# Column maxima spread by a turn of one broadcast column, and foreign edges left out of the joint pass's gathers

## What was changed

In both passes the diagonal and the matmul with ones go; TensorE instead transposes a matrix that is the column of maxima broadcast along its free axis, with the identity as the other operand. In the joint pass a new function `marks` computes for each edge its offset within the tile and whether its destination lies in the group of 32, and adds 8192 to the source index where it does not (from tile 2 on; for tiles 0 and 1 it adds 0). The gathers of tile h wait for the marks of tile h, and from tile 2 on they check the index against the last row of the table and leave such rows out. Marks of tiles 0 and 1 run at the start of the pass, those of tile t + 2 behind the shift of tile t. The offset, which `edge_logits` computed, is now double buffered and comes from `marks`.

```diff
                 def column_max(u):
                     dve.wait_ge(zt_full, u + 1)
                     if u:
-                        dve.wait_ge(dg_done, u)
+                        dve.wait_ge(mrow_full, u)
                     dve.tensor_reduce(mcol[:, :], zbank[:, 0:P], AX.X, ALU.max).then_inc(mcol_done, 1)
-                    dve.wait_ge(mcol_done, u + 1)
-                    if u:
-                        dve.wait_ge(mrow_full, u)
-                    dve.tensor_scalar(dg[:, :], keep["ident"][:, :], mcol[:, 0:1], None, ALU.mult).then_inc(dg_done, 1)
...
                 def edge_spread(u):
-                    pe.wait_ge(dg_done, u + 1)
-                    pe.matmul(zbank[:, P:2 * P], ones[:, :], dg[:, :], start=True, stop=True).then_inc(mrow_full, 1)
+                    pe.wait_ge(mcol_done, u + 1)
+                    pe.transpose(zbank[:, P:2 * P], mcol[:, 0:1].to_broadcast([P, P]), keep["ident"][:, :]).then_inc(mrow_full, 1)
...
                 def gathers(h):
-                    pool.wait_ge(e_in[h % 4], 16 * GR * (h // 4 + 1))
+                    pool.wait_ge(pick_done, h + 1)
                     pool.sem_inc(gather_go, 1)
...
                         for k in range(GR):
-                            pool.indirect_dma_start(rows[:, place(h, c) + k, :], None, tab,
-                                                    bass.IndirectOffsetOnAxis(ap=e[h % 4][:, 0, k * SLOTS + c:k * SLOTS + c + 1], axis=0)).then_inc(rows_in[h % 2], 16)
+                            at = bass.IndirectOffsetOnAxis(ap=e[h % 4][:, 0, k * SLOTS + c:k * SLOTS + c + 1], axis=0)
+                            if h < 2:
+                                pool.indirect_dma_start(rows[:, place(h, c) + k, :], None, tab, at).then_inc(rows_in[h % 2], 16)
+                            else:
+                                pool.indirect_dma_start(rows[:, place(h, c) + k, :], None, tab, at,
+                                                        bounds_check=bound, oob_is_err=False).then_inc(rows_in[h % 2], 16)
...
+                def marks(h):
+
+                    dve.wait_ge(e_in[h % 4], 16 * GR * (h // 4 + 1))
+                    if h >= 2:
+                        dve.wait_ge(other_done, h - 1)
+                    dve.tensor_scalar(rel[h % 2][:, :, :], e[h % 4][:, 1, :].rearrange("p (k c) -> p c k", k=GR), -float(h * P), None,
+                                      ALU.add).then_inc(rel_done, 1)
+                    dve.wait_ge(rel_done, h + 1)
+                    if h:
+                        dve.wait_ge(pick_done, h)
+                    if h >= 2:
+                        dve.wait_ge(zt_full, h - 1)
+                    far = zmax[:, 0:S].rearrange("p (c k) -> p c k", k=GR)
+                    src = e[h % 4][:, 0, :].rearrange("p (k c) -> p c k", k=GR)
+                    dve.scalar_tensor_tensor(out=far, in0=rel[h % 2][:, :, :], scalar=-0.5 * (TW - 1),
+                                             in1=ramp[:, 0:P:TW].unsqueeze(1).to_broadcast([P, SLOTS, GR]), op0=ALU.add,
+                                             op1=ALU.subtract).then_inc(cen_done, 1)
+                    dve.wait_ge(cen_done, h + 1)
+                    dve.tensor_tensor(far, far, far, ALU.mult).then_inc(sqr_done, 1)
+                    dve.wait_ge(sqr_done, h + 1)
+                    dve.tensor_scalar(far, far, 0.25 * TW * TW, float(FAR) if h >= 2 else 0.0, ALU.is_gt,
+                                      ALU.mult).then_inc(far_done, 1)
+                    dve.wait_ge(far_done, h + 1)
+                    dve.tensor_tensor(src, src, far, ALU.add).then_inc(pick_done, 1)
+
                 def edge_logits(h):
...
-                    dve.wait_ge(e_in[h % 4], 16 * GR * (h // 4 + 1))
-                    if h:
-                        dve.wait_ge(z1_done, h)
-                    dve.tensor_scalar(rel[:, :, :], e[h % 4][:, 1, :].rearrange("p (k c) -> p c k", k=GR), -float(h * P), None,
-                                      ALU.add).then_inc(rel_done, 1)
...
                 qt_low(0)
                 qt_low(1)
+                if merged:
+                    marks(0)
                 for g in range(6):
                     maxima(0, g)
+                if merged:
+                    marks(1)
...
                         if merged and t < NT and g == 5:
                             edge_shift(t)
+                        if merged and t + 2 < NT and g == 5:
+                            marks(t + 2)
```

More of the change, by code:

```diff
@@ L758, in mix_keys @@
         dsum, kd = s.sb("dsum", [P, HEADS]), s.sb2("kd", [P, HEADS])
-        rmax, dgm, top = s.sb("rmax", [P, 1]), s.sb("dgm", [P, P]), s.sb("top", [P, 1])
+        rmax, top = s.sb("rmax", [P, 1]), s.sb("top", [P, 1])
         run, neg, alpha = s.sb2("run", [P, 1]), s.sb("neg", [P, 1]), s.sb2("alpha", [P, 1])
@@ L765, in mix_keys @@
         (ones_set, acc_set, vsum_set, run_set, gemm_full, kc_done, vc_done, kt_full, kth_done, ktl_done, sq_done, dsum_done, kd_done,
-         dash_full, mx_done, nr_done, exp_done, rmax_done, dgm_done, top_full, top_done, run_done, neg_done, rd_done, sc_done,
+         dash_full, mx_done, nr_done, exp_done, rmax_done, top_full, top_done, run_done, neg_done, rd_done, sc_done,
          alpha_done, vs_done, vsum_done, cx_full, acc_done, eps_full, eps_done) = (s.sem(n) for n in (
              "ones_set", "acc_set", "vsum_set", "run_set", "gemm_full", "kc_done", "vc_done", "kt_full", "kth_done", "ktl_done",
-             "sq_done", "dsum_done", "kd_done", "dash_full", "mx_done", "nr_done", "exp_done", "rmax_done", "dgm_done",
+             "sq_done", "dsum_done", "kd_done", "dash_full", "mx_done", "nr_done", "exp_done", "rmax_done",
              "top_full", "top_done", "run_done", "neg_done", "rd_done", "sc_done", "alpha_done", "vs_done", "vsum_done",
@@ L779, in mix_keys @@
             wt, zmax = s.sb2("wt", [P, 2, P]), s.sb("zmax", [P, P])
-            mcol, dg, den, rden = s.sb("mcol", [P, 1]), s.sb("dg", [P, P]), s.sb("den", [P, 1]), s.sb("rden", [P, 1])
+            mcol, den, rden = s.sb("mcol", [P, 1]), s.sb("den", [P, 1]), s.sb("rden", [P, 1])
             outb = s.sb("outb", [P, D])
@@ L784, in mix_keys @@
             (gather_go, ef_done, ids_full, rel_done, cen_done, sqr_done, far_done, pick_done, other_done, pen_done, z1_part,
-             z2_done, z3_done, zmax_done, zt_full, mcol_done, dg_done, mrow_full, shift_done, wt_done, num_full, den_done,
+             z2_done, z3_done, zmax_done, zt_full, mcol_done, mrow_full, shift_done, wt_done, num_full, den_done,
              rden_done, out_done) = (s.sem(n) for n in (
                  "gather_go", "ef_done", "ids_full", "rel_done", "cen_done", "sqr_done", "far_done", "pick_done", "other_done",
-                 "pen_done", "z1_part", "z2_done", "z3_done", "zmax_done", "zt_full", "mcol_done", "dg_done", "mrow_full",
+                 "pen_done", "z1_part", "z2_done", "z3_done", "zmax_done", "zt_full", "mcol_done", "mrow_full",
                  "shift_done", "wt_done", "num_full", "den_done", "rden_done", "out_done"))
@@ L1087, in row_max @@
                     if t:
-                        dve.wait_ge(dgm_done, t)
+                        dve.wait_ge(top_full, t)
                     dve.tensor_reduce(rmax[:, :], r[:, :], AX.X, ALU.max).then_inc(rmax_done, 1)
-                    dve.wait_ge(rmax_done, t + 1)
-                    if t:
-                        dve.wait_ge(top_full, t)
                     if t == NT - 1:
+                        dve.wait_ge(rmax_done, t + 1)
                         dve.wait_ge(c_in, 16 * (3 if merged else 1))
                         dve.tensor_tensor(rmax[:, :], rmax[:, :], pad[:, :], ALU.add).then_inc(rmax_done, 1)
-                        dve.wait_ge(rmax_done, t + 2)
-                    dve.tensor_scalar(dgm[:, :], keep["ident"][:, :], rmax[:, 0:1], None, ALU.mult).then_inc(dgm_done, 1)
                 def running_max(t):
@@ L1342, in spread_max @@
                 def spread_max(t):
-                    pe.wait_ge(dgm_done, t + 1)
+                    pe.wait_ge(rmax_done, t + 1 if t < NT - 1 else t + 2)
                     if t:
@@ L1347, in spread_max @@
                         pe.wait_ge(pick_done, min(t + 3, NT) if t else 2)
-                    pe.matmul(cx[:, 0:P], ones[:, :], dgm[:, :], start=True, stop=True).then_inc(top_full, 1)
+                    pe.transpose(cx[:, 0:P], rmax[:, 0:1].to_broadcast([P, P]), keep["ident"][:, :]).then_inc(top_full, 1)
                 def index_turns(t):
@@ L2028, in mix_out @@
         if merged:
-            ramp, ones = s.sb("ramp", [P, P]), s.sb("ones", [P, P])
+            ramp = s.sb("ramp", [P, P])
             e = [s.sb(f"e{b}", [P, 2, S], I32) for b in range(4)]
@@ L2032, in mix_out @@
             ald, own = s.sb2("ald", [P, P]), s.sb2("own", [P, TROW2])
-            rel = s.sb("rel", [P, SLOTS, GR])
+            rel = s.sb2("rel", [P, SLOTS, GR])
             wt = s.sb2("wt", [P, SLOTS, GR, TW])
```

(29 more changed lines are left out.)

## What the kernel has to compute

```python
def _gat_layer(x, src, dst, W, a_src, a_dst, bias, concat):
    # 53125 edges sorted by dst, 3125 nodes
    h = (x @ W).reshape(N, H, C)
    e = leaky_relu(al_s[src] + al_d[dst], 0.2)
    m = segment_max(e, dst, num_segments=N)
    ex = exp(e - m[dst])
    denom = segment_sum(ex, dst, num_segments=N)
    alpha = ex / (denom[dst] + 1e-16)
    return segment_sum(h[src] * alpha[:, :, None], dst, num_segments=N)
# linear attention, keys:
    m = max(data_dash, axis=(-3, -2, -1))
    k_prime = ratio * (exp(data_dash - diag - m) + EPS)
```

## Where the time went without the edit

| What | Measured |
|---|---|
| Time, median of 3 runs | 3612.31 us (3608.21 to 3612.55) |
| Profiled execution, its time and its span | 3608.52 us, 3606.7 us |
| TensorE / VectorE / GpSimd busy over the span | 86% / 55% / 42% |
| First pass, 400 to 800 us: TensorE / VectorE / GpSimd busy, DMA share, granted clock | 396.2 / 277.7 / 294.9 us of 400, 0.84, 1.00 |
| Joint pass, 2300 to 2500 us: the same | 187.7 / 129.2 / 147.1 us of 200, 0.94, 1.00 |
| Spread matmuls, records and mean: first pass's edges, keys, joint pass | 200 of 329 ns, 50 of 274 ns, 50 of 308 ns |
| Gathers, count, mean busy, idle before them by issue: first pass | 576, 1035 ns, 157.8 us |
| The same, joint pass | 500, 984 ns, 134.6 us |
| GpSimd in 2300 to 2700 us waiting for edge sums | 32.8 us in 26 waits |
| First and last turn of the joint pass's maxima (25 in all) | 2273.2 and 2972.4 us |
| Offset of the edges (`m_rel`), mean | 178 ns |

### One profiled run, no edit

How to read it: one execution, slowest core, us unless ns; L and a number is a source line. 1 busy time by engine, 2 the same in 40 slices (tenths; PEclk the granted TensorE clock), 3 DMA queues, 4 the chain that set the end, 5 groups by cost and what they waited for, 6 DMA issues and landing times. The chain is left out here.

```text
span 3606.7 us, 63210 instructions
## 1 busy us (share of the span) xinstructions
PE 3100.3 (86%) x21874; PEld 2539.0 (70%) x21875; DVE 1988.5 (55%) x4631; ACT 1124.2 (31%) x2417; POOL 1505.5 (42%) x1496
## 2 busy tenths in 40 slices
PE   5994899999999979999899995899999996589920
PEld 4983677777777658889899995666666654489920
DVE  6763566767676644444522221666666664633357
ACT  1332343444444333333422221333333322223311
POOL 1232677777777500000000001777777761233346
PEclk8996999999999989999999997899999996599965
DMA  5655788888888465544565664999999985566767
GB/s 183 205 180 176 237 258 265 267 263 262 263 266 266 156 196 146 139 133 132 174 91 88 86 87 128 356 328 328 323 325 328 326 284 184 162 202 237 241 222 252
DMA packets 274652, 788.62 MB, mean 219 GB/s; under 512 B 81182, under 2 KB 94209, under 8 KB 270118
## 3 DMA queue, kind: packets, MB, share of 16 engines
q0 software_dynamic: 96640, 416.68, 35.3%
q1 hardware_dynamic: 177702, 368.01, 34.7%
HBM read 678.31 MB, written 167.42 MB: 234 GB/s over the span
## 5 line engine op out<-in xcount | busy, mean ns | idle before, releaser
L923 POOL DMA_INDIRECT k_rows<-tab,k_pick x576 | 596.3, 1035 | 235.1 <-issue 157.8
L2144 POOL DMA_INDIRECT m_rows<-tab,m_e x500 | 491.8, 984 | 200.6 <-issue 134.6
L1383 PE MATMUL k_num<-k_rows,k_wt 128*32 128x384 f32 (+1 forms) x3200 | 283.0, 494 | 14.6 <-ACT k_wt L1015 14.6
L142 PE MATMUL g_prod<-g_w_hi,g_h_h 128*128 128x384 f32 x768 | 257.2, 335 | 2.3 <-DVE g_h_l L1749 2.3
L143 PE MATMUL g_prod<-g_w_lo,g_h_h 128*128 128x384 f32 x768 | 257.2, 335 | 0.0
L144 PE MATMUL g_prod<-g_w_hi,g_h_l 128*128 128x384 f32 x768 | 257.2, 335 | 0.0
L1644 PE MATMUL f_prod<-f_a_h,f_w_hi 128*128 128x512 f32 (+1 forms) x672 | 253.7, 378 | 2.1 <-DVE f_w_lo L1587 2.1
L1646 PE MATMUL f_prod<-f_a_h,f_w_lo 128*128 128x512 f32 (+1 forms) x672 | 246.4, 367 | 0.0
L1645 PE MATMUL f_prod<-f_a_l,f_w_hi 128*128 128x512 f32 (+1 forms) x672 | 246.2, 366 | 0.0
L1713 POOL MEMSET g_row<- 128x1 f32 x2 | 0.1, 101 | 541.7 <-POOLq L109 541.7
L1580 DVE TENSOR_TENSOR f_a_l<-f_turn,f_a_h 128x512 fp32r<-128x512 f32 (+1 forms) x168 | 98.9, 629 | 210.6 <-ACT f_a_h L1547 210.6
(11 more groups left out here) (356 smaller groups left out, 7708.6 us busy)
## 6 DMA issues: line engine op xcount, KB each, us to landing
agg<-k_outb SPq DMA_DIRECT2D x100, 384.0 KB
f_a_in<-agg SPq DMA_DIRECT2D x100, 384.0 KB, 7.1
g_h<-h SPq DMA_DIRECT2D x25, 1024.0 KB, 12.1
ys<-e_y SPq DMA_DIRECT2D x56, 384.0 KB
h<-f_e SPq DMA_DIRECT2D x16, 1024.0 KB, 5.1
tab<-q_xn SPq DMA_DIRECT2D x25, 388.5 KB, 6.0
tab<-g_row SPq DMA_DIRECT2D x25, 385.5 KB, 4.5
m_own<-tab SPq DMA_DIRECT2D x25, 385.5 KB, 9.3
```

The costliest lines, as they stand in the source:

```text
L142: pe.matmul(out, x_hi[k], w_hi[k], start=(k == 0), stop=False)
L923: pool.indirect_dma_start(rows[:, place(u, n), :], None, dram["tab1"], at, bounds_check=bound, oob_is_err=False).then_inc(rows_in[i], 16)
L1383: mm = pe.matmul(num[i][o, 0:n], wt[u % 2][:, v, o], rows[:, place(u, 2 * (half + v) + g), a:a + n], start=(v == 0), stop=(v == 1), tile_p ...
L2144: pool.indirect_dma_start(rows[:, place(h, c) + k, :], None, tab, bass.IndirectOffsetOnAxis(ap=e[h % 4][:, 0, k * SLOTS + c:k * SLOTS + c ...
```

## On the chip

The kernel needs nearly the same time, 0.44% less.

The changed kernel takes 3593.35 us (median of 12 runs, 3589.40 to 3603.46) beside 3610.03 us for the kernel before in 12 runs (3604.92 to 3612.93). The ratio is 0.9956 with a 95% interval of 0.9948 to 0.9964: faster by 0.44%, some 16 us. The forecast was 3594 us.

The account below looks back on a forecast made before the run. TensorE was taken to bound both passes. Spreads 14 and 3 us less, shorter chain 5 us less, start 4 us more: about 18 us less, 3594 us, 8 in 10 between 3578 and 3610 us.

Parts of the forecast that it names:

- the spreads of the first pass: First edge pass, TensorE: one matmul record instead of two for 125 spreads saves 9 to 20 us, entered as 14 us.
- the shorter chain in the joint pass: Joint pass: the edges' offset leaves the chain to the column maxima, saving 0.2 us a tile over 25 tiles, 5 us.
- the start: Joint pass's beginning: tile 0's gathers wait for marks behind the second split, so first logits come some 4 us later.
- the spreads of the joint pass: Joint pass, TensorE: one record instead of two for 25 spreads saves 1.5 to 4 us, entered as 3 us.
- VectorE's multiplication: Both passes: the VectorE multiplications that go, 0.3 to 0.5 us each, are mostly off TensorE's path; no term in the sum.
- upper bound of 20 us: First pass: top of the 9 to 20 us saving for 125 spreads; by the records, one may save 0.16 us.
- the rows left out: Joint pass gathers: the bytes saved, perhaps a sixth of the gathers, should buy little directly, as almost nothing waits for rows.
- The way to slower: Joint pass: bounds-checked gathers make GpSimd the limit, 34 us more over 24 tiles, about 3630 us; slower had chance 0.08.
- 30.5 us a tile: Joint pass, GpSimd as limit: 20 x 1.31 + 2 us plus 2.3 us of ring waits, against 29.1 us now.

## Looking back

### Why the prediction was right

The prediction said that the kernel would take 3594 us, some 18 us less, and it took 3593.35 us. Of its four terms two came out (the spreads of the first pass, 14 us for 13.8 us, and the shorter chain in the joint pass, 5 us for 5.4 us), one was half of the cost (the start, 4 us for 8.0 us) and one was not there (the spreads of the joint pass, 3 us for 0.4 us). A fifth, VectorE's multiplication, it put at nothing, and that was worth 6.9 us. These three errors nearly cancel, so the mechanism was right in the main, but that the total is met within 1 us is luck.

**The main cause: the spread in the first pass.** (A spread makes the column of maxima a row that every partition holds.) The first pass became 20.7 us shorter from its first to its last spread (897.5 to 876.8 us), and a kernel with the first pass of the change and the joint pass of before took 0.9938 (0.9924 to 0.9952) of the time before, at least as little as the full change (0.9956). Of the 20.7 us, 13.8 us come from TensorE doing one turn in place of a matmul in two records: that is the difference between the kernel before and one with the turn and with VectorE's multiplication still ahead of it. The other 6.9 us come when the multiplication goes too.

**Right: TensorE's path, 14 us.** The prediction saw that TensorE bounds the pass, 396.2 of 400 us busy, and that a spread would cost it less for 125 times; from the start of a spread to the next work it was 0.32 us and is 0.16 us. Its upper bound of 20 us was that saving 125 times over (its lower one, 9 us, was a slip: 0.32 - 0.26 us, 125 times, is 7.5 us), and the 14 us lay between them. The pass got 13.8 us, since with the turn, and the multiplication still there, TensorE met waits that the longer spread had covered: 5.5 us instead of 1.5 us for VectorE's scaling of the values, and 5.6 us instead of none for ScalarE's copy of them. The Trainium skill, "TensorE: Matmul & The Clock Gate", Part 4: PE-mode transpose, gives about 275 ns for a 128x128 turn of bf16 within a kernel; the trace agrees roughly, with medians of 274 ns (joint pass) and 323 ns (first pass) for the f32 turns that spread the maxima. But such a duration is not what one more turn costs: where each turn was issued twice, the second took 0.11 us up to the next work, and the pass grew by only 6.4 us for 125 of them, because TensorE then waited less for other engines. The same page's Terms call the transpose mode 4 times faster for f32; no run here shows that factor, since the spread's start-to-start time halved.

**Wrong: VectorE's multiplication is off the path.** The prediction called the multiplications "mostly off it" and gave them no term. Put back in the first pass alone, they made it 6.9 us longer (876.8 to 883.7 us). Not because the spread comes later: its weight loads stand idle for 60.6 us with the multiplication and 60.9 us without (of 865 us of the pass). But on VectorE the multiplication stands ahead of the scaling of the values, and behind one spread in four TensorE's next product waits for that scaling: its weight loads waited 11.4 us in 24 waits with the multiplication put back and wait 3.4 us in 6 without. From the spreads' starts to the next work TensorE took 25.4 us in all with it and 18.3 us without, 7.1 us, which is the whole difference.

**Wrong: the spread in the joint pass, 3 us.** There it is worth 0.4 us by the starts of TensorE's records (13.7 us in all from the spreads to the next work before, 13.3 us after). Behind the spread comes a projection that waits for VectorE's residual, before and after. This is the kernel before,

```profile
2509.98 0.55 DVE L2254 TENSOR_TENSOR m_x<-m_pj,m_x 128x384 f32<-128x384 f32 x1
2510.01 0.44 PE L2457 MATMUL m_zbank<-m_dg,m_ones 128*128 128x128 f32 x2
2510.59 3.81 PE L2446 MATMUL m_pj<-m_w,m_at 128*128 128x384 f32 x11
```

and this the changed one, start us, us, engine, line, operation and, in brackets, the idle time before it:

```profile
2498.09 0.55 DVE L2252 TENSOR_TENSOR m_x<-m_pj,m_x 128x384 f32<-128x384 f32 x1
2498.12 0.27 PE L2478 MATMUL m_zbank<-keep_ident,m_m 128*128 128x128 f32 x1
2498.69 4.14 PE L2467 MATMUL m_pj<-m_w,m_at 128*128 128x384 f32 x12 [0.29 <-DVE m_x L2252]
```

The projection starts 0.6 us behind the residual's start in both; the shorter spread has become a wait of 0.3 us a tile.

**Right: the offset leaves the chain to the maxima, 5 us.** The 24 periods of the joint pass became 6.2 us shorter (699.2 to 693.0 us), and with the offset computed once more in that chain 5.4 us of them came back (698.4 us).

**Right in kind, half the size: the start of the joint pass, 4 us.** Because the gathers of its first tile wait for the marks, and those stand behind the second split of a query tile on VectorE, the first turn of maxima came 8.0 us later behind the last product before the pass (64.9 to 72.9 us), and VectorE waited 11.8 us for the rows of tile 0. With the gathers of the first two tiles waiting only for their edges it came at 65.3 us. The forecast saw the cause; the step that failed is when the rows are there. It let the last gather of tile 0 start 12 us later and the first logits 4 us later, which leaves the rows some 5 us from that gather to VectorE. The gather started 9 us later (57.2 instead of 48.2 us behind the last product), and the rows could be read only 11.8 us behind its start. Before, VectorE came to them 12.8 us behind that gather, so that only 1 us of the delay found room and not 8 us.

**Right: the rows left out buy nothing.** With all rows fetched and everything else as changed the DMA share went from 0.87 back to 0.94, and the 24 periods took 693.1 us instead of 693.0 us.

**The way to slower did not come.** It needed GpSimd to become the limit through the bounds check. The checked gathers take 1038 ns on average where the others took 984 ns, but GpSimd's waits for edge sums to free rows of the ring shrank from 55.4 to 10.1 us between 2290 and 2960 us: the check was paid out of them. The prediction's 30.5 us a tile counted these waits as if they stayed; without their 2.3 us its sum is 28.2 us, under the 28.9 us that a tile takes now.

Together: 20.7 us less in the first pass, 8.0 us more at the joint pass's start, 6.2 us less in its tiles and some 2 us more at its end (where kernels with the same joint pass differ by as much), about 17 us less where 16.7 us were measured between the medians. These sums are of one execution each, and the two differ by 11.2 us in all, since stretches that the change does not touch were some 6 us longer in that of the changed kernel.

What stays open: whether the 13.8 us of the swap are owed to the second record alone was not tried, and that TensorE's waits for VectorE and ScalarE grew as its spreads shrank was read from one execution each. What the earlier gathers of the first two tiles bring in time is open too: the kernel with them took 0.9947 (0.9928 to 0.9966) of the time before, too wide to tell 8 us from none.

### What to carry to other kernels

An operation can be on the path through what stands behind it on its own engine: the spread did not start later for VectorE's multiplication, but the scaling behind it ended later, and taking the multiplication out gave 6.9 us. The name that a view gives to the end of an idle time is not yet a cost: the waits of the spread's weight loads that are put down to VectorE are 19.2 us with the multiplication and 3.8 us without, and their whole idle time is 61 us either way. Compare start to start. A shorter operation counts only where the next one on its engine is not waiting for something else: the same swap gave 13.8 us for 125 spreads in one pass and 0.4 us for 24 in the other. When a new step is put ahead of transfers, let the first tiles, which need nothing of it, go around it: by the traces the first maxima then came 7.6 us sooner.

### What the runs showed of the hardware that was not expected

Rows that a gather leaves out do not vanish from its work. With some 10,000 rows less (31.12 MB less, rows of 771 four-byte numbers) the software queue counts the same 96640 packets, and the packets under 512 B, over all queues, rise from 81182 to 86011. GpSimd's time for one gather does not fall either: the median is 998 ns with the check and rows left out, 998 ns with the check and no row left out, and 946 ns for unchecked gathers (the first two tiles of the same runs, and all 500 of the kernel before). The check costs 52 ns a gather, and leaving rows out gives none of it back.
